# Longer sorted groups with one spill gather a period in a graph-recommendation kernel

### What does this kernel compute?

```python
def spmm(h):
    return segment_sum(adj_val[:, None] * h[adj_col], adj_row, num_segments=N)
h = E; acc = E
for _ in range(2):
    h = l2norm(spmm(h))
    acc = acc + h
g = acc / 3
hidden = g[items]
seq = take_along_axis(hidden, alias_inputs[..., None], axis=1)
mask = (inputs != 0)[..., None]
hs = sum(seq * mask, 1) / sum(mask, 1)
nh = tanh(concat([flip(pos_emb), seq], -1) @ w1)
nh = sigmoid(nh @ glu1_w.T + glu1_b + (hs @ glu2_w.T)[:, None, :])
sess = sum((nh @ w2 * mask) * seq, 1)
scores = (12 * l2norm(sess)) @ l2norm(g).T
```

### What does the change do?

A sorted group now has 14 edges a partition, 1792 in all, on the same 32 places a block. An edge that gets no place is taken out of the sorted slots; its source, row and value are kept, one such edge a partition and period. One more gather a period fetches their source rows, and one more product for each of the three sorted groups adds them. The slow path takes a group only if its rows span over 128 or some partition has two such edges. There are 17 periods, four groups ahead of them, and a tail of 64 edges (one gather). The sort places its edges three at a time in 14 steps, not four at a time in 9. Loops over periods are unrolled otherwise, and 5 score tiles are computed ahead, not 14.

```diff
-    BQ = 12
+    BQ = 14
-    PIECE = 4
+    PIECE = 3
...
+            def gather_period(table, layer, i, x):
+                k = (layer * PERIODS + x) % 2
+                for m in range(DIRECT):
+                    gather_group(table, (ALONE + m) % SETS, direct_use(layer, i, m))
+                    if m == 2:
+                        pool.wait_ge(spill_ready, i + (layer * PERIODS + 1))
+                        pool.sem_inc(pool_go, 1)
+                        gather(spill[:, k, :], table, spill_idx[:, k:k + 1], spill_landed)
...
+                if with_spill(u):
+                    pe.wait_ge(spill_landed, 16 * (layer * PERIODS + i + 1))
+                    last = mm(banks[PART_BANK[u // PU]], spill[:, (layer * PERIODS + i) % 2, :], bsel[:, u % 2, CU - 1, :],
+                              start=False, stop=True)
...
+            def spill_columns(layer, i, x):
+                k = (layer * PERIODS + x) % 2
+                if layer == 0:
+                    act.wait_ge(sorted_groups, i + 1)
+                if layer or x >= 2:
+                    act.wait_ge(bsummed, i * UNITS + (unit_at(layer, 0) - UNITS + 1))
+                nc.scalar.copy(spill_idx[:, k:k + 1], spill_col[:, bass.ds(i, 1)]).then_inc(spill_ready, 1)
...
+                if with_spill(u):
+                    at = bass.ds(i * PART + u // PU, 1)
+                    v.tensor_scalar(bsel[:, u % 2, CU - 1, :], iota, spill_row[:, at], spill_val[:, at], ALU.is_equal, ALU.mult
+                                    ).then_inc(bsel_ready, 1)
...
-                dve.wait_ge(sort_step, sort_at(n, S_RANK - 4))
+                dve.wait_ge(sort_step, sort_at(n, S_RANK - 13))
+                v.tensor_scalar(spilled, erank[:, :], float(TILE), None, ALU.is_ge).then_inc(sort_step, 1)
                 v.scalar_tensor_tensor(eslot[:, :], etile_i, float(TILE), erank[:, :], ALU.mult, ALU.add).then_inc(sort_step, 1)
-                v.tensor_reduce(most_rank, erank[:, :].rearrange("p (a r) -> p a r", r=BQ), AX.X, ALU.max).then_inc(sort_step, 1)
+                dve.wait_ge(sort_step, sort_at(n, S_RANK - 11))
+                v.scalar_tensor_tensor(eslot[:, :], spilled, float(P), eslot[:, :], ALU.mult, ALU.add).then_inc(sort_step, 1)
+                v.tensor_tensor(over_col, spilled, col[:, at], ALU.mult).then_inc(sort_step, 1)
+                v.tensor_tensor(over_row, spilled, rowrel[:, at], ALU.mult).then_inc(sort_step, 1)
+                v.tensor_tensor(over_val, spilled, val[:, at], ALU.mult).then_inc(sort_step, 1)
+                v.tensor_reduce(over_sum, spilled, AX.X, ALU.add).then_inc(sort_step, 1)
...
-        AHEAD = 14
+        AHEAD = 5
```

More of the change, by code:

```diff
@@ L72, in session_graph_scores @@
     U_SCALE = 2 * W
-    assert CHUNKS <= P and (CH - 1) * LANES < BLK and BQ % PIECE == 0
+    SELECTS = PART * (CH + 1)
+    assert CHUNKS <= P and (CH - 1) * LANES < BLK and EDGES % PIECE == 0 and -(-CH * (PU - 1) // PU) + CU > CH
     ADDS = DIRECT + PART
@@ L102, in session_graph_scores @@
     UNROLL = 4
-    REST_UNROLL = (PERIODS - 2 - CPERIODS) // 2
-    assert (PERIODS - 2) % UNROLL == 0 and CPERIODS % CSTEPS == 0 and 2 * REST_UNROLL == PERIODS - 2 - CPERIODS
+    TURNS = (PERIODS - 2) // UNROLL
+    assert CPERIODS % CSTEPS == 0 and PERIODS % 2 == 1
     def positions(t):
@@ L136, in session_graph_scores @@
         arena = sb("arena", [P, L * 2 * D])
-        temps = sb("temps", [P, 4 * QR + SHARED + 3 * D])
+        temps = sb("temps", [P, 4 * QR + SHARED])
         stages = sb("stages", [P, NSTAGE * SW])
@@ L170, in session_graph_scores @@
         folded = take(PART * P).rearrange("p (a s) -> p a s", a=PART)
+        spill = take(2 * D).rearrange("p (k d) -> p k d", k=2)
+        spill_col = take(PERIODS).bitcast(I32)
+        spill_idx = take(2).bitcast(I32)
+        spill_row = take(PERIODS * PART)
+        spill_val = take(PERIODS * PART)
         take = carve(temps)
@@ L177, in session_graph_scores @@
         shared = take(SHARED)
-        glu_sb = take(2 * D).rearrange("p (w d) -> p w d", w=2)
-        pos_sb = take(D, L)
+        glu_sb = temps[:, 4 * QR - 2 * D:4 * QR].rearrange("p (w d) -> p w d", w=2)
         take = carve(temps)
@@ L183, in session_graph_scores @@
         first_f = take(NG, 1)
+        pos_sb = take(D, L)
         take = carve(temps, QR)
@@ L191, in session_graph_scores @@
         pairs = take(EDGES * BQ).rearrange("p (a r x) -> p a r x", r=BQ, x=BQ)
+        spilled = take(EDGES)
+        over_col, over_row, over_val = (take(EDGES) for _ in range(3))
+        assert 2 * PIECE * P + 2 * D <= 2 * QR and EDGES * (BQ + 4) <= 2 * PIECE * P
         take = carve(shared)
@@ L217, in session_graph_scores @@
         marks = sb("marks", [P, 6 * PART])
-        most_row, most_rank, over_rank, okb, badb = (marks[:, x * PART:(x + 1) * PART] for x in range(5))
+        most_row, val_sum, okb, badb = (marks[:, x * PART:(x + 1) * PART] for x in (0, 1, 3, 4))
+        over_sum, col_sum, twice = (marks[:, 2 * PART + x:2 * PART + x + 1] for x in range(3))
         bad16 = marks[:, 5 * PART:6 * PART].bitcast(F16)[:, 0:PART]
@@ L305, in session_graph_scores @@
         bsummed = sem("bsummed")
+        spill_ready = sem("spill_ready")
+        spill_landed = sem("spill_landed")
         pool_go = sem("pool_go")
@@ L370, in chunks, with with_spill, selects_done @@
         def chunks(u):
-            first, end = (CH * x // PU for x in (u % PU, u % PU + 1))
+            first, end = (-(-CH * x // PU) for x in (u % PU, u % PU + 1))
             return range(u // PU * CH + first, u // PU * CH + end)
-        def chunks_done(layer, u):
-            return layer * PERIODS * CHUNKS + u // PU * CH + CH * (u % PU) // PU
+        def with_spill(u):
+            return u % PU == PU - 1
+        def selects_done(layer, u):
+            return layer * PERIODS * SELECTS + u // PU * (CH + 1) - (-CH * (u % PU) // PU)
         def units_of(m):
@@ L423, in part_bank_free @@
             return add_place(layer, i, (0, DIRECT_ADD[1], DIRECT_ADD[3])[k], first) + 1
-        S_HOT, S_CODES, S_RANK, S_SLOTS, S_PLACE, S_ALL = 8, 16, 27, 45, 52, 58
+        S_HOT, S_CODES, S_RANK, S_SLOTS, S_PLACE, S_ALL = 8, 16, 36, 64, 71, 78
         def sort_at(n, step):
@@ L432, in session_graph_scores @@
         SORT = {"columns": None, "hot": (None, 1, 2), "order": 4, "pairs": 4, "codes": 5, "ranks": (6, 8, 9), "slots": 10, "bad": 16,
-                "ninths": {11: (0, 1), 12: (2, 3), 13: (4, 5), 14: (6, 7), 15: (8,)}, "copy": 15, "fold": 16, "decode": 17, "place": 19}
-        SORT_ALONE = {"columns": 0, "hot": (0, 0, 0), "order": 0, "pairs": 0, "codes": 0, "ranks": (1, 1, 1), "slots": 1, "bad": 4,
-                      "ninths": {2: (0, 1, 2), 3: (3, 4, 5), 4: (6, 7, 8)}, "copy": 4, "fold": 4, "decode": 4, "place": 5}
+                "ninths": {11: (0, 1, 2), 12: (3, 4, 5), 13: (6, 7, 8), 14: (9, 10, 11), 15: (12, 13)}, "copy": 15, "fold": 16, "decode": 17, "place": 19}
+        SORT_ALONE = {"columns": 0, "hot": (0, 0, 0), "order": 0, "pairs": 0, "codes": 0, "ranks": (1, 1, 1), "slots": 1, "bad": 3,
+                      "ninths": {1: (0, 1, 2), 2: (3, 4, 5, 6, 7), 3: (8, 9, 10, 11, 12, 13)}, "copy": 3, "fold": 3, "decode": 3}
         steppers = {}
@@ L679, in _ @@
                     pool.wait_ge(h_stored, 16 * (QUADS + 1))
[L680 to L684, removed]
+                for m in range(ALONE):
+                    gather_group(table, m % SETS, used(layer, m % SETS) + m // SETS)
+                gather_period(table, layer, 0, 0)
+                with pool.Fori(0, (PERIODS - 1) // 2) as i:
+                    for x in range(2):
+                        gather_period(table, layer, i * 2 + (1 + x), 1 + x)
                 gather_group(table, TAIL_SET, used(layer, TAIL_SET) + NDIRECT // SETS, TP, TQ)
@@ L742, in block_sums @@
                     pe.wait_ge(acc_done, part_bank_free(layer, i, u // PU, first))
-                pe.wait_ge(bsel_ready, i * CHUNKS + chunks_done(layer, u + 1))
+                pe.wait_ge(bsel_ready, i * SELECTS + selects_done(layer, u + 1))
                 for c, b in enumerate(chunks(u)):
                     last = mm(banks[PART_BANK[u // PU]], brows[:, u % 2, c * D:(c + 1) * D], bsel[:, u % 2, c, :],
-                              start=b % CH == 0, stop=b % CH == CH - 1)
+                              start=b % CH == 0, stop=False)
+                if with_spill(u):
+                    pe.wait_ge(spill_landed, 16 * (layer * PERIODS + i + 1))
+                    last = mm(banks[PART_BANK[u // PU]], spill[:, (layer * PERIODS + i) % 2, :], bsel[:, u % 2, CU - 1, :],
+                              start=False, stop=True)
                 last.then_inc(bsummed, 1)
@@ L767, in sort_sums @@
                 for e in when["ninths"].get(m, ()):
-                    a, part = e * PIECE // BQ, e * PIECE % BQ
                     pe.wait_ge(sort_step, sort_at(n, S_RANK + 2 * (e + 1)))
                     for c in range(PIECE):
```

(44 more changed lines are left out.)

### What does the profiler show before the change?

One profiled execution on the slowest core, in us unless ns is written; L12 is line 12 of the kernel. 1 busy time (PEld: TensorE's weight loads), 2 busy tenths in 40 slices (PEclk: granted clock), 3 DMA queues, 4 the chain that ended last, 5 costly groups with the idle time before them and its releaser, 6 DMA issues.

```text
span 2925.5 us, 99219 instructions
## 1 busy us (share of the span) xinstructions
PE 2577.6 (88%) x36445; PEld 2115.9 (72%) x36446; DVE 2006.0 (69%) x6098; ACT 1846.3 (63%) x4610; POOL 2088.2 (71%) x2040
## 2 busy tenths in 40 slices
PE   3799999999999999995899999999999999577888
PEld 2688887878878787783688878878888888434444
DVE  6687777778778788752377778777776766434454
ACT  1477777777777777772366667666766766434553
POOL 6777777777777777763777777777777777477630
PEclk8799999999999999996799999999999999758888
DMA  6412111111112111114122222222222222112323
GB/s 139 69 50 57 53 53 55 53 52 55 53 53 60 53 52 55 53 51 131 53 69 62 61 69 69 61 69 61 69 68 62 68 62 69 46 52 95 130 90 155
DMA packets 185723, 200.36 MB, mean 68 GB/s; under 512 B 103512, under 2 KB 142386, under 8 KB 185234
## 3 DMA queue, kind: packets, MB, share of 16 engines
q0 software_dynamic: 65024, 133.10, 16.1%
q1 hardware_dynamic: 120210, 60.75, 7.5%
HBM read 155.19 MB, written 38.51 MB: 66 GB/s over the span
## 4 chain that ended last, share of the span: by engine, by line
PE 42%; POOL 25%; issue 15%; ACT 8%; DVE 7%; DMA 1%; DVEq 1%; SPq 0%; POOLq 0%; ACTq 0%
POOL arena L632 25%; PE py L733 10%; PE win L712 7%; PE win L745 6%; PE py L745 4%; ACT stages L1042 3%; PE pt L772 3%; PE pm L722 2%; PE py L933 2%; PE pt L924 2%; DVE temps L1438 2%; ACT arena L1030 2%; DVE arena L1368 1%; DVE stages L1395 1%; PE win L942 1%
## 5 line engine op out<-in xcount | busy, mean ns | idle before, releaser
L632 POOL DMA_INDIRECT arena<-in_L_rec_E,idx_ring x916 | 1012.6, 1105 | 295.5 <-issue 269.1
L632 POOL DMA_INDIRECT arena<-h_scratch,idx_ring x916 | 881.9, 963 | 321.4 <-issue 320.2
L733 PE MATMUL py<-gnat,arena 128*32 128x128 f32 x21600 | 750.5, 277 | 92.8 <-ACT stages L1042 65.7
L733 PEld LDWEIGHTS py<-gnat,arena 128*32 128x32 f32 x21600 | 553.6, 110 | 181.4 <-issue 106.8
L1030 ACT ACTIVATE arena<-pm,stages 128x512 f16<-128x512 f32 (+1 forms) x756 | 485.8, 643 | 180.9 <-PE pm L722 173.0
L1391 DVE TENSOR_SCALAR stages<-arena,stages 128x128 f32<-128x128 f32 x1350 | 386.5, 364 | 247.9 <-PE win L745 123.3
L1368 DVE TENSOR_SCALAR arena<-arena 128x128 f32<-128x128 f32 x1840 | 495.6, 364 | 63.6 <-PE win L712 46.7
L745 PE MATMUL win<-stages 128*128 128x128 f32 x3600 | 536.4, 290 | 0.8 <-DVE stages L1391 0.8
L712 PE MATMUL win<-arena 128*128 128x128 f32 (+1 forms) x3088 | 440.1, 293 | 100.4 <-DMA arena<-h_scratch,idx_ring 53.0
L1049 ACT ACTIVATE arena<-arena,stages 128x512 f32<-128x512 f16 (+1 forms) x756 | 511.6, 677 | 23.6
L745 PEld LDWEIGHTS win<-stages 128*128 128x128 f32 x3600 | 440.3, 191 | 101.2 <-issue 76.8
(11 more groups left out here) (223 smaller groups left out, 2453.8 us busy)
## 6 DMA issues: line engine op xcount, KB each, us to landing
scores<-stages SPq DMA_DIRECT2D x24, 768.0 KB, 3.4
arena<-in_L_rec_E,idx_ring POOLq DMA_INDIRECT x916
arena<-h_scratch,idx_ring POOLq DMA_INDIRECT x916
h_scratch<-temps SPq DMA_DIRECT2D x24, 256.0 KB
small<-in_L_rec_E SPq DMA_DIRECT2D x24, 256.0 KB
g_scratch<-temps SPq DMA_DIRECT2D x24, 256.0 KB
scores<-arena SPq DMA_DIRECT2D x8, 768.0 KB, 3.3
arena<-g_scratch,cidx POOLq DMA_INDIRECT x100, 2.5
```

Of the source, the lines that this page charges most:

```text
L632: nc.gpsimd.indirect_dma_start(dst, None, src, bass.IndirectOffsetOnAxis(ap=index, axis=0)).then_inc(s, 16)
L733: last = mm(brow_ps[at, c * D:(c + 1) * D], oh[:, u % 2, c * P + j * TILE:c * P + (j + 1) * TILE], gnat_b[:, min(b % CH * LANES + j, BLK - ...
```

### How long did it take before?

| | before |
|---|---|
| median of 3 runs | 2926.26 us (2924.41 to 2939.82) |
| profiled execution | 2927.56 us, span 2925.5 us |
| TensorE products busy | 2577.6 us, 88% |
| GpSimd busy | 2088.2 us, 71% |
| VectorE busy | 2006.0 us, 69% |
| ScalarE busy | 1846.3 us, 63% |
| chain that ended last | TensorE 42%, GpSimd 25%, issue 15% |

### What was expected?

TensorE was taken to set the pace in both layers, GpSimd close behind. 2926 - 130 (periods) - 25 (groups, gathers) + 19 (layer 1) + 63 (layer 0) = 2853 us, between 2800 and 2895 us in 8 of 10 cases.

### What happened to the run time?

Change in run time: -1.4%.

The changed kernel takes 2886.45 us (median of 4 runs, 2883.91 to 2896.21) against 2926.15 us: 40 us less, a ratio of 0.9859 with a 95% interval of 0.9824 to 0.9894. The forecast was 73 us less.

What follows compares the result with a forecast made beforehand.

Steps and rivals of the forecast that it cites:

- Which engine sets the pace: Both graph layers: TensorE sets the pace, busy 1136 of 1220 us and 964 of 1020 us, with GpSimd close behind.
- A period less in each layer, two groups and three gathers less: Both layers: one period each goes, 130 us; 19 gathers a layer go too, counted as 25 us for both.
- the 25 us that were counted for groups and gathers: Both layers: saving from two groups ahead of the first period and three tail gathers, at most 24 us in layer 1.
- The spill's gather and products: Each period: three more products, 0.9 us of TensorE, gather seldom waited for; layer 1 period 62.0 us, 19 us in 17.
- The sort in layer 0: Layer 0 periods: 1.4 us for more edges, 1.4 us for VectorE's chain, 0.9 us for products; 3.7 us, 63 us in 17.
- VectorE's term: Layer 0's sort: VectorE's longer chain lets 1.4 us a period show.
- VectorE as the danger: Layer 0: VectorE's sort chain sets the period, about 78 us, 80 us more; session stage 10 us longer; 2943 us; no separate chance.
- The session stage: After the layers, 406 us: score tiles only move from one batch's end into the next; counted as nothing.

### Why the time was inside the range and the sum was not right

**The main cause.** The change takes a period out of each layer, 69.3 + 60.9 = 130 us by the times before. The kernel got only 40 us faster, and not the 73 us of the forecast, because each remaining period of layer 0 became 8.0 us longer, 77.4 us after 69.3 us, where 3.7 us had been counted. Of the 8.0 us, 5.8 us are two new costs between VectorE and TensorE in the sort. With a third buffer for what the sort hands over, and without the nine operations that record the spilled edges, the period was 71.5 us and the kernel took 2794.89 us in place of 2886.45 us. That kernel leaves out the spilled edges' share of the sums, so it shows what the two costs take and is not a kernel to use.

**Which engine sets the pace.** The prediction said that TensorE does, with GpSimd close behind. In layer 1 that held: TensorE was busy for 922 of 980 us at a clock of 1.00. In layer 0 it was busy for 90% of the time, but what made the period longer is mostly an exchange between VectorE and TensorE in the sort, and GpSimd waited 130 us for indices within 1000 us. One reading was wrong and changed nothing: the 53 us that TensorE's direct sums waited for gathered rows in the kernel before are those of layer 1 alone; layer 0 has another 19 us.

**A period less in each layer, two groups and three gathers less.** This was right. Layer 1 came from 1173.4 to 1118.2 us, 55 us less for 57 us forecast, if 15 of the 25 us that were counted for groups and gathers are put there.

**The spill's gather and products.** Right for layer 1: a period was put at 62.0 us, 1.1 us up, and took 980 / 773 x 49 = 62.1 us, at 773 gathers in 980 us and 49 a period. The spilled rows' gather behind the third group did not hold up that layer: TensorE waited for it for 1.5 us in those 980 us.

**The sort in layer 0: here the prediction failed.** It let 1.4 us a period show for VectorE's longer chain, beside 0.9 us for the products and 1.4 us for a sixth more of sorted edges. The last two fit as a sum: with both new costs taken away the period is 71.5 us, 2.2 us over the old one, where they had been put at 2.3 us, and TensorE's products are busy for 2.3 us more. VectorE's term was not 1.4 us but 5.8 us, for two reasons that the prediction did not look for. The sort hands its edges from VectorE to TensorE in pieces, between the units (the steps of a period in which TensorE picks rows from the node table):

- *A third piece on two buffers.* The sort used to hand TensorE at most two pieces between two units, in two buffers. The change makes the pieces smaller and hands over three, still in two buffers, so VectorE can make the third only when TensorE has finished the first, and TensorE, whose next products stand behind that piece, then waits for it. VectorE stood 78 us for it between 200 and 1200 us. With a third buffer these waits are gone, the period is 73.9 us, and the kernel takes 2832.77 us, 53.7 us less.
- *Nine small operations at a place where TensorE has nothing else to do.* They take 1.13 us a period, but they stand just ahead of the first piece. TensorE idles for 1.84 us there instead of 0.94 us before the change, after another 1.25 us of waiting that it did not have before. Over the next 5.4 us it is then granted between 0.50 and 0.80 of its clock, and in a period at 0.50 the 32 products of a unit take 1.94 us and not 1.08 us. Without the nine operations the idle time is 0.71 us, the clock stays at 1.00 in that place in thirteen of sixteen periods, the period is 74.7 us, and the kernel takes 2844.83 us, 41.6 us less, of which the operations' own time is 18 us. The Trainium skill's page "TensorE: Matmul & The Clock Gate", section "HAM oscillation — how this bites in real kernels", tells of a loop in which waits of TensorE for transfers bring the half clock back in every pass, so that its cost is paid in each and not once. The trace agrees, with waits for VectorE: every period of layer 0 was granted only 0.94 to 0.98 of the clock, where all but the first had 1.00 before the change.

The two were set against each other as the main cost. They nearly add: 53.7 and 41.6 us alone, 91.6 us together.

**VectorE as the danger.** The case named for a slower kernel had VectorE's sort chain set the period at about 78 us, and the session stage 10 us longer, for 2943 us. The period came to 77.4 us, but not because VectorE's work filled it: VectorE was busy for 974 of the 1238 us of these periods. With the two costs taken away it was busy for 952 of 1145 us. The period was long because the two engines waited for each other. The measured time is 57 us under that case, and 35 us of these are the session stage's, which got 25 us shorter and not 10 us longer.

**The session stage: counted as nothing, worth 25 us.** It was taken as a mere shift of score tiles between batches. But the tiles computed ahead stand in TensorE's order in the last slots of a batch, among the transpositions and projections of the next one, and what follows them there is the next batch's mean, without which its gate cannot start. With 14 tiles ahead that mean waits 60.8 us in four batches, with 5 it waits 39.8 us. The Trainium skill's page "PSUM — Partial Sum Buffer", section "Engine vs sequencer instructions", says that products start and finish in the order of the program; the waits of the mean agree. With 14 tiles put back alone, the kernel takes 2915.89 us, 29.4 us more than with 5, and the layers hardly move.

**The sum.** Layer 0 was forecast at -16 us and came to +49 us, 65 us more than forecast. The session stage was forecast at 0 and came to -25 us. Layer 1 was 2 us off. So the 42 us between the profile's -31 us and the forecast -73 us are accounted for: 65 - 25 + 2. By the medians the miss is 33 us, as the profiled execution of the changed kernel was 9.8 us over the median; where those 9.8 us lie is not known. That the time fell inside the range was luck: two misses partly cancelled. With 14 tiles ahead, so without the gain in the session stage, it was 2915.89 us, and the range ended at 2895 us. What was not tried is whether the nine operations could be placed, unchanged, where TensorE has other work.

### What carries over to other kernels?

When a change cuts work into other pieces, count how many are handed over between two points at which the other engine does something else, and compare that with the number of buffers: one piece too many turned an overlap into a round trip here, at 3.5 us a period. Price a chain of tiny operations by where it stands and not by its length alone: 1.1 us ahead of an idle TensorE cost 2.7 us a period here, since the clock fell with it. And work done ahead of time is not free when the next stage's first step stands behind it in the same engine's order: nine score tiles more there cost 29.4 us.

### What did the runs show of the hardware?

In one period of the changed kernel, idle times of TensorE of 1.25 and 1.84 us with 1.13 us of products between them were followed by half the clock for over 5 us. With nine small VectorE operations left out, idle times of 1.15 and 0.71 us in the same place were followed by the full clock. Over the 5.4 us behind that place the changed kernel was granted 0.50 to 0.80 in its sixteen periods, the kernel without the nine operations 1.00 in thirteen and 0.77 to 0.82 in three. So 1.13 us of idle time less also made TensorE's products 1.6 us a period shorter, 67.6 us after 69.2 us.
